# A hand-ordered attention and expert kernel: a new order of the engines' work in a turn, the second normalise on VectorE, the counting on GpSimd, and no products of constants

## The chip, the cores and the metric

The kernel runs on one core of a Trainium2 chip. The metric is device time in microseconds (us) of one execution. The page and the trace come from one profiled execution; the runs beside it were only timed.

## The reference, cut to what matters

64 sequences of 64 tokens, width 128, so 4096 tokens. Two sublayers, each with a residual:

```
x = x + attention(layernorm(x), ctx, ctx)   # 16 heads of 8; |i-j| <= 64 masks nothing at length 64
x = x + ffn(layernorm(x))
```

The ffn normalises once more (with gamma and beta), computes one shared expert for every token and one routed expert of eight, chosen by the largest router logit and weighted by its softmax probability. An expert is `silu(h @ w1.T) @ w2.T` with ternary weights, quantised at run time by the mean of their absolute values.

## The kernel before, in words

`block_program` writes one instruction stream for each engine by hand. Nothing reorders them: an engine takes its instructions in the order in which the Python code issues them, and waits on semaphores.

**Stage one** runs over 16 chunks of 256 tokens in 18 turns (`LATE = NCH + 2`). Each engine has a `body(c, r, k)`, called once for each turn, whose order of calls is what the change rewrites. A chunk passes through several turns. In turn c:

- chunk c+3 is normalised (`normalise`, ScalarE), turned (`turn_x`, TensorE), and projected (`proj_q`, `proj_k`). ScalarE writes the fp16 upper parts (`q_hi`, `k_hi`), VectorE the remainders (`q_lo`, `k_lo`).
- SyncE's queue stores these terms to DRAM with eight DMAs (`store_terms(c + 3)`), and then loads the terms of chunk c+2 in another layout with five (`load_terms(c + 2)`, one for `q_t`, four for `k_t`).
- two tiles of chunk c go through attention. T = 2c and 2c+1 number the tiles. `scores_a` makes scores into two banks, VectorE's `maxima` takes their negated row maxima, `turn_negmax` turns these, ScalarE copies them (`keep_negmaxT`), `scores_st` makes the scores the other way round with the maxima added, ScalarE exponentiates, `attend` multiplies by V, VectorE divides.
- `scores_a` of the first tile of chunk c+1 is made one turn early, in turn c. It is the first user of the terms of chunk c+1, which `load_terms` fetched in turn c-1.
- chunk c-1 gets its output projection (`turn_attn`, `proj_o`), residual and second variance; chunk c-2 its second normalisation (`normalise2`, `turn_n2`, `keep_hT`), its router (`route`), the pick of the expert (`pick_top` to `pick_onehot`), its place (`count`, `place_...`) and the scatter of its rows to DRAM.

There are two buffers (r = c mod 2) of stored and of loaded terms. So `store_terms(c + 3)` first waits until the load of chunk c+1 has landed, since both use the same buffer in DRAM, and `load_terms(c + 2)` waits until `scores_st` has read chunk c's terms for the last time.

`turn_negmax` has three extra products ahead of it (`keep_awake(3)`), of two constants, whose result nobody reads.

Turns 0, 1 and 2 also quantise five blocks of expert weights on VectorE (`quantised`).

**Stage two**, from about 258 us on, runs the experts over 40 tiles of gathered rows in 20 steps. The change does not touch it. Between the stages VectorE computes a table of tiles.

Of the kernel before, what the change touches and what calls it, by code (L numbers as in the profile page):

```python
# [59 lines left out]
def block_program(nc, x_in, ctx_in, wts_in, ffn_in, out):  # L60
# [14 lines left out]
    with ExitStack() as stack:  # L75
# [59 lines left out]
        negmean2 = sb("negmean2", [P, 2])  # L135
        nmr2 = sb("nmr2", [P, 2])
# [6 lines left out]
        onehot = sb("onehot", [P, 2, EXPERTS])  # L143
# [5 lines left out]
        pos8 = sb("pos8", [P, 2, EXPERTS])  # L149
        pos8m = sb("pos8m", [P, 2, EXPERTS])  # L150
        dest = sb("dest", [P, 2, 2], I32)
        token_no = sb("token_no", [P, 2])
# [83 lines left out]
        qk_hi_done = sem("qk_hi_done")  # L236
        qk_lo_done = sem("qk_lo_done")
        v_done = sem("v_done")
        a_done = sem("a_done")
        max_done = sem("max_done")  # L240
        negmax_turned = sem("negmax_turned")
        negmaxT_ready = sem("negmaxT_ready")
        st_done = sem("st_done")
        e_done = sem("e_done")
# [26 lines left out]
        gate_chain = sem("gate_chain")  # L271
        place_chain = sem("place_chain")
# [63 lines left out]
        def _(sp):  # L336
# [20 lines left out]
            def store_terms(c, r, used):  # L357
                if used:
                    sp.wait_ge(terms_loaded[r], twos(c, r, -2) * 5)
                for qk in range(2):  # L360
                    sp.wait_ge(qk_lo_done, c * 2 + 1 + qk)
                    carry_waits(sp)
                    for t in range(4):
                        part = t % 2 if qk == 0 else t // 2
                        sp.dma_start(qk_dram[r, qk, :, t], qk_hl[:, r, qk, part, :]).then_inc(terms_stored[r], 16)  # L365

            def load_terms(c, r, used):
                sp.wait_ge(terms_stored[r], twos(c, r, 0) * 8)
                carry_waits(sp)
                if used:  # L370
                    sp.wait_ge(st_done, (c - 1) * 4)
# [56 lines left out]
        def _(pool):  # L428
            n = [0]

            def then(ins):
# [26 lines left out]
                     (token_no[:, :], [[TILE, 2]], 0, 1),  # L458
# [23 lines left out]
            def scale2(c, k):  # L482
# [5 lines left out]
                pool.wait_ge(rstd2_done, c * 2 + 1)  # L488
                nc.gpsimd.tensor_tensor(nmr2[:, :], negmean2[:, :], rstd2[:, :], ALU.mult).then_inc(rstd2_done, 1)  # L489

            def scatter(c, r, k):
# [4 lines left out]
                pool.wait_ge(row_done, c + 1)  # L496
                carry_waits(pool)
# [4 lines left out]
            def body(c, r, k):  # L502
# [5 lines left out]
                if has(k + 4):  # L508
                    x_scale(c + 4, r, k + 4)
                if has(k - 1):  # L510
                    scale2(c - 1, k - 1)
                if has(k - 2):
                    scatter(c - 2, r, k - 2)
# [19 lines left out]
        def _(pe):  # L533
# [30 lines left out]
            def scores_a(T, r, i, k):  # L564

                if i == 0:
                    pe.wait_ge(terms_loaded[r], k)
                for hh in range(2):
                    if T is not None:
                        pe.wait_ge(max_done, T * 2 - 1 + hh)  # L570
                    for b in range(2):
                        for q in (2 * hh, 2 * hh + 1):
                            t0 = i * TILE + b * S
                            last = mm(A[hh][b * S:(b + 1) * S, (q % 2) * 256:(q % 2 + 1) * 256],  # L574
                                      q_t[:, r, q, t0:t0 + S], k_t[:, r, q, 2 * i + b].rearrange("p m s -> p (m s)"), start=True, stop=True,
                                      skip_group_check=True)
                    last.then_inc(a_done, 1)

            def keep_awake(times):

                for _ in range(times):
                    mm(M2[:, 128:512], identb[:, :], sel[:].rearrange("p a b c -> p (a b c)")[:, 0:384], start=True, stop=True)  # L582

            def turn_negmax(T, i, before_it):
                before_it()
                keep_awake(3)
                pe.wait_ge(max_done, T * 2 + 2)
                tr(M2[:, :].bitcast(BF16)[:, 0:P], negmax[:, i, :], identb[:, :]).then_inc(negmax_turned, 1)

            def scores_st(T, r, i, k):  # L590

                pe.wait_ge(negmaxT_ready, T + 1)
                for hh in range(2):
                    if k >= 1:
                        pe.wait_ge(e_done, T * 2 - 1 + hh)
                    for pr in range(4):
                        pair = 4 * hh + pr
                        q, m = pair // 2, (pair % 2) * 2
                        mm(ST[hh][:, pr * 128:(pr + 1) * 128], sel[:, pair].rearrange("p a b -> p (a b)"), negmaxT[:, i, :],  # L599
# [795 lines left out]
```

## Time and profile before

| | us |
|---|---|
| median of 3 timed runs (lowest, highest) | 350.88 (349.73, 352.66) |
| the profiled execution's own time | 349.57 |
| its span | 347.7 |
| TensorE busy | 265.7 (76%) |
| VectorE busy | 193.5 (56%) |
| ScalarE busy | 181.8 (52%) |
| GpSimd busy | 123.3 (35%) |

The span is from the first to the last recorded instruction; the execution's own time lies 1.9 us above it. Busy shares are averages over both stages. PE is TensorE, DVE is VectorE, ACT is ScalarE, POOL is GpSimd, SPq is SyncE's queue issuing DMAs. PEclk is the granted clock as a share of 2.4 GHz, so 0.50 is the lower of its two levels, 1.2 GHz.

### The profile page before, as it was taken

The numbers are of one execution on the slowest core, as the hardware profiler recorded it, in microseconds if no ns is written. First come the engines' busy times: TensorE is split into PE (matmuls) and PEld (weight loads), VectorE is DVE, ScalarE is ACT, GpSimd is POOL, SyncE is SP. The second block draws the span as 40 slices with busy tenths as digits, with TensorE's granted clock in tenths as the row PEclk, the third lists the DMA queues.
The fourth block names the chain that finished last, engine by engine and source line by source line (L and its number), as shares of the span: only waits on it lengthen the run. The fifth ranks groups of instructions, "written<-read, shape, count | busy, mean of one in ns | idle before, by whom it ended". The sixth has DMA issues, their size and how long they took to land.

```text
span 347.7 us, 10604 instructions
## 1 busy us (share of the span) xinstructions
PE 265.7 (76%) x3493; PEld 222.6 (64%) x3494; DVE 193.5 (56%) x857; ACT 181.8 (52%) x449; POOL 123.3 (35%) x176
## 2 busy tenths in 40 slices
PE   1585996677998989897889888969205979699960
PEld 0383775565777877676778777758203968688850
DVE  4433347566668666774676556645771546455530
ACT  1436065362676667665756656561005857577720
POOL 7910011020452345423523344343110256645562
PEclk9996589896999999999989999975655999999995
DMA  7154665753554345534543562001013334434210
GB/s 237 41 104 140 153 211 173 206 171 77 128 137 122 84 126 132 128 89 109 139 99 102 132 166 58 18 34 44 2 46 108 81 107 121 120 84 125 75 34 0
DMA packets 64496, 37.05 MB, mean 107 GB/s; under 512 B 36782, under 2 KB 59570, under 8 KB 64192
## 3 DMA queue, kind: packets, MB, share of 16 engines
q1 hardware_dynamic: 61632, 30.07, 33.5%
q0 software_dynamic: 2816, 6.37, 5.2%
q8 instruction: 27, 0.44, 0.5%
q14 instruction: 21, 0.17, 0.2%
HBM read 20.60 MB, written 16.33 MB: 106 GB/s over the span
## 4 chain that ended last, share of the span: by engine, by line
PE 38%; SPq 20%; DMA 11%; DVE 10%; issue 9%; ACT 6%; POOL 4%; POOLq 1%; DVEq 0%; ACTq 0%
SPq L365 11%; DMA k_t<-qk_terms 9%; PE bank L801 9%; SPq L374 5%; PE bank L782 3%; PE bank L667 3%; PE bank L787 3%; PE bank L669 2%; PE bank L547 2%; PE bank L632 2%; PE bank L615 2%; PE bank L599 2%; PE bank L603 2%; DVE negmax L1052 2%; PE bank L672 1%
## 5 line engine op out<-in xcount | busy, mean ns | idle before, releaser
L524 POOL DMA_INDIRECT out<-o_rows,o_idx x40 | 39.3, 983 | 48.9 <-DVE o_idx L1348 41.4
L1052 DVE TENSOR_REDUCE negmax<-bank 128x8 bf16<-128x512 f32 x64 | 42.1, 684 | 14.4 <-PE bank L574 14.4
L487 POOL TENSOR_TENSOR rstd<-w2var,minus_half 128x2 f32<-128x2 f32 x16 | 11.2, 697 | 102.8 <-DVE w2var L1094 102.8
L881 ACT ACTIVATE e_t<-bank,lne 128x512 f32<-128x512 f32 x64 | 42.1, 683 | 8.1 <-PE bank L603 8.0
L801 PE MATMUL bank<-t,g 128*128 128x128 f32 (+1 forms) x320 | 40.4, 280 | 0.0
L499 POOL DMA_INDIRECT rows_by_expert<-rows,dest x32 | 32.0, 1001 | 22.5 <-issue 13.9
L615 PE MATMUL bank<-v_t,e_t 128*64 128x18 f32 x1024 | 36.3, 214 | 4.6 <-DVE attn L1064 4.4
L615 PEld LDWEIGHTS bank<-v_t,e_t 128*64 128x64 f32 x1024 | 33.7, 140 | 8.6 <-ACT e_t L881 4.9
L801 PEld LDWEIGHTS bank<-t,g 128*128 128x128 f32 x320 | 37.8, 194 | 0.0
L599 PE MATMUL bank<-negmaxT,sel 128*128 128x128 bf16 x256 | 35.2, 228 | 0.9 <-ACT negmaxT L875 0.8
L603 PE MATMUL bank<-q_t,k_t 128*128 128x64 f16 x512 | 35.3, 199 | 0.0
L603 PEld LDWEIGHTS bank<-q_t,k_t 128*128 128x128 f16 x512 | 33.1, 102 | 0.4
L1338 DVE SCALAR_TENSOR_TENSOR o_part<-bank,in_rows 128x128 f32<-128x128 f32 x40 | 12.2, 346 | 31.0 <-PE bank L801 20.6
L599 PEld LDWEIGHTS bank<-negmaxT,sel 128*128 128x128 bf16 x256 | 26.0, 101 | 1.6 <-ACT negmaxT L875 0.8
L574 PE MATMUL bank<-k_t,q_t 128*64 128x256 f16 x256 | 21.0, 288 | 7.5 <-DMA k_t<-qk_terms 7.5
L470 POOL TENSOR_TENSOR rstd<-veps,minus_half 128x2 f32<-128x2 f32 x16 | 11.4, 715 | 40.0 <-DVE veps L1031 39.9
L963 ACT ACTIVATE h<-bank,wts 128x256 f32<-128x256 f32 x20 | 11.3, 564 | 27.2 <-PE bank L773 26.8
L976 ACT ACTIVATE g<-bank,s 128x128 f32<-128x128 f32 x80 | 22.9, 382 | 0.1
L1040 DVE SCALAR_TENSOR_TENSOR qk_hl<-bank,wts,qk_hl 128x256 f16<-128x256 f32 x16 | 7.8, 484 | 26.9 <-ACT qk_hl L857 26.9
L582 PE MATMUL bank<-sel,identb 128*128 128x384 bf16 x96 | 22.7, 349 | 0.0
L895 ACT ACTIVATE rows<-rows,nmr,rstd 128x128 f32<-128x128 f32 x32 | 14.1, 486 | 15.8 <-POOL nmr L489 15.8
L971 ACT ACTIVATE g<-bank,s 128x256 f32<-128x256 f32 x40 | 16.7, 470 | 8.0 <-PE bank L782 7.4
(166 smaller groups left out, 612.1 us busy)
## 6 DMA issues: line engine op xcount, KB each, us to landing
qk_terms<-qk_hl SPq DMA_DIRECT2D x128, 64.0 KB
in_rows<-rows_by_expert SPq DMA_DIRECT2D x40, 130.0 KB
q_t<-qk_terms SPq DMA_DIRECT2D x16, 256.0 KB
k_t<-qk_terms SPq DMA_DIRECT2D x64, 64.0 KB
w_in<-in_ffn SPq DMA_DIRECT2D x3, 768.0 KB, 5.4
rows_by_expert<-zeros SPq DMA_DIRECT2D x8, 130.0 KB, 2.6
x_all<-in_x SPq DMA_DIRECT2D x1, 1024.0 KB, 6.1
c_t<-in_ctx SPq DMA_DIRECT2D x1, 1024.0 KB, 8.6
```

The lines of the kernel that those rows point to most:

```text
L365: sp.dma_start(qk_dram[r, qk, :, t], qk_hl[:, r, qk, part, :]).then_inc(terms_stored[r], 16)
L499: nc.gpsimd.indirect_dma_start(by_expert, bass.IndirectOffsetOnAxis(ap=dest[:, r, i:i + 1], axis=0), rows[:, r, i, :], None).then_inc(scat ...
L524: nc.gpsimd.indirect_dma_start(out, bass.IndirectOffsetOnAxis(ap=o_idx[:, r, i:i + 1], axis=0), o_rows[:, r, i, :], None, bounds_check=TOK ...
L574: last = mm(A[hh][b * S:(b + 1) * S, (q % 2) * 256:(q % 2 + 1) * 256], q_t[:, r, q, t0:t0 + S], k_t[:, r, q, 2 * i + b].rearrange("p m s - ...
L582: mm(M2[:, 128:512], identb[:, :], sel[:].rearrange("p a b c -> p (a b c)")[:, 0:384], start=True, stop=True)
L599: mm(ST[hh][:, pr * 128:(pr + 1) * 128], sel[:, pair].rearrange("p a b -> p (a b)"), negmaxT[:, i, :], start=True, stop=False, skip_group_ ...
L603: last = mm(ST[hh][:, pr * 128 + b * S:pr * 128 + (b + 1) * S], k_t[:, r, q, 2 * i + b, m:m + 2, :].rearrange("p m s -> p (m s)"), q_t[:, ...
L615: last = mm(AV[64 * b:64 * b + 64, pair * 2 * VW:(pair + 1) * 2 * VW], e_t[:, i, pair // 4, pair % 4, b, :], v_t[:, r, 2 * i + b, pair].re ...
L801: last = mm(o, g32[:, r, w, c, i * TILE:(i + 1) * TILE], wt, start=(c == 0), stop=(c == 1))
L881: fn(e_t[:, i, hh].rearrange("p a b c -> p (a b c)"), ST[hh][:, :], ACT.Exp, bias=lne_col, scale=SCALE).then_inc(e_done, 1)
L976: last = fn(g32[:, r, 1, c, i * TILE:(i + 1) * TILE], F1[r][1][:, c * CH + i * TILE:c * CH + (i + 1) * TILE], ACT.Silu, scale=s1[:, bass.d ...
L1052: v.tensor_reduce(negmax[:, i, 8 * hh:8 * hh + 8], A[hh][:, :].rearrange("p (a b) -> p a b", b=S), X, ALU.max, negate=True).then_inc(max_d ...
```

## The change

The order of calls in the bodies of TensorE, ScalarE and VectorE is rewritten. `scores_a` and `scores_st` now come in halves (`hh` is the bank), placed apart, and each half has semaphores of its own; so have the q and k terms. `scores_a` of the next chunk stands before `turn_x` in the turn instead of behind all projections, and its second half behind them. `k` is projected before `q`. `keep_awake` is gone. `normalise2` moves from ScalarE to VectorE, which takes away the negated means times deviations (`nmr2`) on GpSimd. The running count of seen experts (`seen`) moves to GpSimd, and starts with each region's offset, so that VectorE adds no offset. The token numbers are written by GpSimd. SyncE's body keeps its order: stores, then loads.

```diff
@@ SyncE (order of the body unchanged)
                 for qk in range(2):
-                    sp.wait_ge(qk_lo_done, c * 2 + 1 + qk)
+                    sp.wait_ge((q_lo_done, k_lo_done)[qk], c + 1)
...
                 if used:
-                    sp.wait_ge(st_done, (c - 1) * 4)
+                    for hh in range(2):
+                        sp.wait_ge(st_done[hh], (c - 1) * 2)
@@ GpSimd
-                pool.wait_ge(rstd2_done, c * 2 + 1)
-                nc.gpsimd.tensor_tensor(nmr2[:, :], negmean2[:, :], rstd2[:, :], ALU.mult).then_inc(rstd2_done, 1)
+
+            def add_seen(c, k):
+
+                pool.wait_ge(onehot_done, c + 1)
+                if k >= 1:
+                    pool.wait_ge(seen_done, c)
+                nc.gpsimd.tensor_tensor(seen2[:, :], seen[:, :], onehot_b[:, 0, :], ALU.add).then_inc(seen_chain, 1)
+                pool.wait_ge(seen_chain, c + 1)
+                pool.wait_ge(pos_done, c + 1)
+                nc.gpsimd.tensor_tensor(seen[:, :], seen2[:, :], onehot_b[:, 1, :], ALU.add).then_inc(seen_done, 1)
+
+            def number_tokens(c, r, k):
...
+                nc.gpsimd.iota(rows[:, r, :, TOKEN], pattern=[[TILE, 2]], base=c * CH, channel_multiplier=1,
+                               allow_small_or_imprecise_dtypes=True).then_inc(token_done, 1)
@@ TensorE
-            def keep_awake(times):
-
-                for _ in range(times):
-                    mm(M2[:, 128:512], identb[:, :], sel[:].rearrange("p a b c -> p (a b c)")[:, 0:384], start=True, stop=True)
...
                 if has(k):
-                    scores_st(c * 2, r, 0, k)
-                    scores_a(c * 2 + 1, r, 1, None)
-                if has(k - 1):
-                    attend(c * 2 - 1, 1 - r, 1, k - 1 + 1)
+                    scores_a(c * 2 + 1, r, 1, 0, None)
                 if has(k + 1):
                     proj_v(c + 1, lambda: pe.wait_ge(attnT_ready, c - 1) if has(k - 2)
-                           else pe.wait_ge(qk_lo_done, (c + 3) * 2))
+                           else pe.wait_ge(k_lo_done, c + 3))
+                if has(k - 1):
+                    attend(c * 2 - 1, 1 - r, 1)
+                if has(k):
+                    scores_a(c * 2 + 1, r, 1, 1, None)
+                    scores_st(c * 2, r, 0, 1)
+                    scores_st(c * 2, r, 0, 0)
+                    turn_negmax(c * 2 + 1, 1, lambda: pe.wait_ge(dest_done, c - 2) if has(k - 3)
+                                else pe.wait_ge(negmaxT_ready, c * 2 + 1))
+                if has(k + 1):
+                    scores_a(c * 2 + 2, 1 - r, 0, 1, twos(c, r, 1) * 5)
                 if has(k + 3):
...
                     turn_x(c + 3, 1 - r, k + 3)
...
                 if has(k + 3):
                     proj_k(c + 3, k + 3, lambda: pe.wait_ge(hT_ready, c - 1) if has(k - 2)
                            else pe.wait_ge(v_done, (c + 2) * 2))
+                    proj_q(c + 3, 1 - r)
+                if has(k):
+                    scores_st(c * 2 + 1, r, 1, 1)
+                if has(k + 1):
+                    scores_a(c * 2 + 2, 1 - r, 0, 0, None)
                 if has(k - 2):
                     route(c - 2, lambda: pe.wait_ge(negmaxT_ready, c * 2 + 2) if has(k)
                           else pe.wait_ge(dest_done, c - 2))
-                if has(k):
-                    attend(c * 2, r, 0, k)
-                if has(k + 1):
-                    scores_a(c * 2 + 2, 1 - r, 0, twos(c, r, 1) * 5)
                 if has(k - 1):
...
+                if has(k):
+                    attend(c * 2, r, 0)
...
+                if has(k):
+                    scores_st(c * 2 + 1, r, 1, 0)
@@ ScalarE
             def body(c, r, k):
-                if has(k):
-                    exponentials(c * 2, 0, 2 * k, 0)
-                    exponentials(c * 2, 0, 2 * k, 1)
-                if has(k - 2):
-                    normalise2(c - 2, r)
                 if has(k + 1):
                     keep_v(c + 1, 1 - r, k + 1)
+                if has(k):
+                    exponentials(c * 2, 0, 2 * k, 1)
                 if has(k + 3):
                     keep_xT(c + 3, 1 - r, k + 3)
                 if has(k):
                     keep_negmaxT(c * 2 + 1, 1, k)
-                if has(k + 3):
-                    q_hi(c + 3, 1 - r, k + 3)
+                    exponentials(c * 2, 0, 2 * k, 0)
                 if has(k - 2):
                     keep_hT(c - 2)
...
+                    k_hi(c + 3, 1 - r, k + 3)
+                    q_hi(c + 3, 1 - r, k + 3)
@@ VectorE
+            def normalise2(c, r):
+
+                dve.wait_ge(rstd2_done, c + 1)
+                for i in range(2):
+                    v.tensor_scalar(rows[:, r, i, 0:D], rows[:, r, i, D:2 * D], mv2[:, i, 0:1], rstd2[:, i:i + 1],
+                                    ALU.subtract, ALU.mult).then_inc(n2_done, 1)
...
+                if has(k + 1):
+                    maxima(c * 2 + 2, 0, k + 1, 1)
                 if has(k + 3):
-                    q_lo(c + 3, 1 - r)
+                    k_lo(c + 3, 1 - r)
+                if has(k + 1):
+                    maxima(c * 2 + 2, 0, k + 1, 0)
+                for e in quantised.get(k, ()):
+                    quantise(e)
...
                     pick_top(c - 2)
                     pick_shift(c - 2, k - 2)
                     pick_rank(c - 2)
                 if has(k + 3):
-                    k_lo(c + 3, 1 - r)
+                    q_lo(c + 3, 1 - r)
```

The first place is TensorE in a middle turn. Before, from the products that make new terms (L547 is `proj_q`, L552 `proj_k`) to the first product that waits for loaded terms:

```order
L547 MATMUL bank<-xT,wts 128x256 [waits xT_ready]
L639 MATMUL bank<-ident,rows 128x128 [waits v_done,n2_done]
...
L552 MATMUL bank<-c_t,wts 128x256 [waits hT_ready,c_loaded3]
L646 MATMUL bank<-wts,hT 128x8 [waits negmaxT_ready,hT_ready]
...
L615 MATMUL bank<-v_t,e_t 64x18 [waits attn_done,e_done]
...
L574 MATMUL bank<-k_t,q_t 64x256 [waits max_done,terms_loaded0]
```

And now the same work (L592 is `scores_a`, L561 `turn_x`, L571 `proj_k`, L566 `proj_q`, L611 the first product of a half of `scores_st`, L660 `route`):

```order
L592 MATMUL bank<-k_t,q_t 64x256 [waits max_done1,terms_loaded0]
...
L561 MATMUL bank<-ident,xn 128x128 [waits x2_done,xn_ready]
...
L571 MATMUL bank<-c_t,wts 128x256 [waits hT_ready,c_loaded3]
L566 MATMUL bank<-xT,wts 128x256 [waits xT_ready]
L611 MATMUL bank<-negmaxT,sel 128x128 [waits e_done1,negmaxT_ready]
...
L592 MATMUL bank<-k_t,q_t 64x256 [waits max_done0]
...
L660 MATMUL bank<-wts,hT 128x8 [waits negmaxT_ready,hT_ready]
```

The wait on the loaded terms stood behind both projections of the turn; now it stands ahead of `turn_x` and both.

The second place is VectorE in a middle turn. Now, from the first half of the next chunk's maxima to the q remainder (L1064 is `maxima`, L1057 `k_lo`, L1119 to L1130 the pick, L1052 `q_lo`):

```order
L1064 TENSOR_REDUCE negmax<-bank 128x8 [waits negmax_turned,a_done1]
L1057 SCALAR_TENSOR_TENSOR qk_hl<-bank,wts,qk_hl 128x256 [waits k_hi_done]
L1064 TENSOR_REDUCE negmax<-bank 128x8 [waits negmax_turned,a_done0]
L1119 TENSOR_REDUCE top<-bank 128x2 [waits logits_done]
L1125 TENSOR_TENSOR shifted<-bank,top 128x16 [waits expo_done,pick_chain]
L1130 SCALAR_TENSOR_TENSOR is_top<-shifted,rank 128x16 [waits shifted_done]
L1052 SCALAR_TENSOR_TENSOR qk_hl<-bank,wts,qk_hl 128x256 [waits q_hi_done]
```

Before (L1040 is `q_lo`, L1045 `k_lo`, L1052 `maxima`):

```order
L1040 SCALAR_TENSOR_TENSOR qk_hl<-bank,wts,qk_hl 128x256 [waits qk_hi_done]
L1103 TENSOR_REDUCE top<-bank 128x2 [waits logits_done]
L1109 TENSOR_TENSOR shifted<-bank,top 128x16 [waits expo_done,pick_chain]
L1114 SCALAR_TENSOR_TENSOR is_top<-shifted,rank 128x16 [waits shifted_done]
L1045 SCALAR_TENSOR_TENSOR qk_hl<-bank,wts,qk_hl 128x256 [waits qk_hi_done]
L1119 TENSOR_REDUCE first<-is_top 128x2 [waits pick_chain]
L1052 TENSOR_REDUCE negmax<-bank 128x8 [waits negmax_turned,a_done]
```

The q remainder, which the queue's first store waits for, stood ahead of the pick and of the next chunk's maxima; now it stands behind both.

## Rows read from the trace of the kernel before

**Rows 1.** The page, part 4: shares of the chain that ended last, by line.

```profile
SPq L365 11%; DMA k_t<-qk_terms 9%; PE bank L801 9%; SPq L374 5%; PE bank L782 3%; PE bank L667 3%; PE bank L787 3%; PE bank L669 2%; PE bank L547 2%; PE bank L632 2%; PE bank L615 2%; PE bank L599 2%; PE bank L603 2%; DVE negmax L1052 2%; PE bank L672 1%
```

**Rows 2.** Timeline of SyncE's queue: start, length, engine, line, what, how many.

```profile
126.89 4.59 SPq L365 DMA_DIRECT2D qk_terms<-qk_hl  x8
131.60 0.43 SPq L372 DMA_DIRECT2D q_t<-qk_terms  x1
...
138.21 4.58 SPq L365 DMA_DIRECT2D qk_terms<-qk_hl  x8
...
162.20 4.58 SPq L365 DMA_DIRECT2D qk_terms<-qk_hl  x8
...
174.46 4.61 SPq L365 DMA_DIRECT2D qk_terms<-qk_hl  x8
...
185.24 4.59 SPq L365 DMA_DIRECT2D qk_terms<-qk_hl  x8
```

**Rows 3.** The chain that ended last, from 109 to 175 us: start, length, what.

```profile
134.07 4.05 DMA k_t<-qk_terms
```

**Rows 4.** Timeline of TensorE: in brackets idle time before a row and its releaser.

```profile
65.29 0.63 PE L574 MATMUL bank<-k_t,q_t 128*64 128x256 f16 x8 [2.83 <-DMA k_t<-qk_terms]
...
81.11 1.07 PE L574 MATMUL bank<-k_t,q_t 128*64 128x256 f16 x8 [2.48 <-DMA k_t<-qk_terms]
82.11 0.69 PE L625 MATMUL bank<-ident,attn 128*128 128x128 f32 x2
...
85.08 0.27 PE L599 MATMUL bank<-negmaxT,sel 128*128 128x128 bf16 x1
...
86.79 0.63 PE L574 MATMUL bank<-k_t,q_t 128*64 128x256 f16 x8
...
217.65 0.61 PE L574 MATMUL bank<-k_t,q_t 128*64 128x256 f16 x8
```

**Rows 5.** Stretches: length, then busy us of each engine, TensorE's granted clock, DMA.

```profile
80.00:81.00 1.00, 0.00 (x0) 0.00 (x0) 0.00 (x0) 0.00 (x0) 0.00 (x0) 0.50 0.08 12
```

**Rows 6.** The chain that ended last, at the start of stage one.

```profile
29.21 1.22 PE bank L547 x2
30.44 0.87 PE bank L552 x2
```

**Rows 7.** ScalarE's instructions by line: busy us, mean ns of one, idle before.

```profile
L881 ACT ACTIVATE e_t<-bank,lne 128x512 f32<-128x512 f32 x64 | 42.1, 683 | 8.1 <-PE bank L603 8.0
...
L895 ACT ACTIVATE rows<-rows,nmr,rstd 128x128 f32<-128x128 f32 x32 | 14.1, 486 | 15.8 <-POOL nmr L489 15.8
...
L889 ACT ACTIVATE hT<-bank,wts 128x256 f32<-128x256 f32 x16 | 8.9, 559 | 5.5 <-PE bank L639 5.4
L875 ACT ACTIVATE negmaxT<-bank 128x128 bf16<-128x128 bf16 x32 | 8.8, 275 | 19.3 <-PE bank L588 19.2
...
L840 ACT ACTIVATE xT<-bank 128x256 f32<-128x256 f32 x16 | 6.1, 383 | 2.5 <-PE bank L542 2.1
```

**Rows 8.** Timeline of two turns: GpSimd, TensorE's `route`, and VectorE's pick and quantising.

```profile
83.09 0.42 DVE L1187 TENSOR_TENSOR w_over<-w_abs,thr 128x256 f16<-128x256 f32 x1
...
84.63 0.16 DVE L1135 TENSOR_REDUCE expsum<-expo 128x2 f32<-128x16 f32 x1
...
185.35 0.17 DVE L1103 TENSOR_REDUCE top<-bank 128x2 f32<-128x16 f32 x1 [1.13 <-PE bank L646]
...
185.86 0.48 DVE L1045 SCALAR_TENSOR_TENSOR qk_hl<-bank,wts,qk_hl 128x256 f16<-128x256 f32 x1
...
191.38 0.19 POOL L489 TENSOR_TENSOR nmr<-negmean,rstd 128x2 f32<-128x2 f32 x1
...
233.73 1.02 PE L646 MATMUL bank<-wts,hT 128*128 128x8 f32 x4 [0.66 <-ACT hT L889]
```

**Rows 9.** The page, part 5: instructions by line, TensorE and VectorE.

```profile
L1052 DVE TENSOR_REDUCE negmax<-bank 128x8 bf16<-128x512 f32 x64 | 42.1, 684 | 14.4 <-PE bank L574 14.4
...
L582 PE MATMUL bank<-sel,identb 128*128 128x384 bf16 x96 | 22.7, 349 | 0.0
```

More of the change, by code:

```diff
@@ L562, in proj_v, with scores_a @@
                 last.then_inc(v_proj, 1)
-            def scores_a(T, r, i, k):
-                if i == 0:
+            def scores_a(T, r, i, hh, k):
+                if k is not None:
                     pe.wait_ge(terms_loaded[r], k)
[L568 to L577, printed above, removed]
@@ L579, in keep_awake @@
-            def keep_awake(times):
-                for _ in range(times):
-                    mm(M2[:, 128:512], identb[:, :], sel[:].rearrange("p a b c -> p (a b c)")[:, 0:384], start=True, stop=True)
+                if T >= 1:
+                    pe.wait_ge(max_done[hh], T)
+                for b in range(2):
+                    for q in (2 * hh, 2 * hh + 1):
+                        t0 = i * TILE + b * S
+                        last = mm(A[hh][b * S:(b + 1) * S, (q % 2) * 256:(q % 2 + 1) * 256],
+                                  q_t[:, r, q, t0:t0 + S], k_t[:, r, q, 2 * i + b].rearrange("p m s -> p (m s)"), start=True, stop=True,
+                                  skip_group_check=True)
@@ L608, in attend @@
-            def attend(T, r, i, k):
-                pe.wait_ge(e_done, T * 2 + 2)
-                if k >= 1:
+                if T >= 1:
+                    pe.wait_ge(e_done[hh], T)
+                for pr in range(4):
+                    pair = 4 * hh + pr
+                    q, m = pair // 2, (pair % 2) * 2
+                    mm(ST[hh][:, pr * 128:(pr + 1) * 128], sel[:, pair].rearrange("p a b -> p (a b)"), negmaxT[:, i, :],
+                       start=True, stop=False, skip_group_check=True)
+                    for b in range(2):
+                        t0 = i * TILE + b * S
+                        last = mm(ST[hh][:, pr * 128 + b * S:pr * 128 + (b + 1) * S],
+                                  k_t[:, r, q, 2 * i + b, m:m + 2, :].rearrange("p m s -> p (m s)"), q_t[:, r, q, t0:t0 + S],
+                                  start=False, stop=True, skip_group_check=True)
@@ L612, in attend @@
+                last.then_inc(st_done[hh], 1)
+            def attend(T, r, i):
+                for hh in range(2):
+                    pe.wait_ge(e_done[hh], T + 1)
+                pe.wait_ge(v_done, T // 2 * 2 + 2)
+                if T >= 1:
                     pe.wait_ge(attn_done, T)
@@ L889, in keep_hT @@
                 fn(hT32[:, :], M1[:, 0:CH], ACT.Identity, bias=ln_col[:, 1:2], scale=ln_col[:, 0:1]).then_inc(hT_ready, 1)
-            def normalise2(c, r):
-                act.wait_ge(rstd2_done, (c + 1) * 2)
-                for i in range(2):
-                    fn(rows[:, r, i, 0:D], rows[:, r, i, D:2 * D], ACT.Identity, bias=nmr2[:, i:i + 1],
-                       scale=rstd2[:, i:i + 1]).then_inc(n2_done, 1)
             lne_col = lne[:, 0:1]
@@ L902, in _ @@
             q_hi(0, 0, 0)
-            k_hi(0, 0)
+            k_hi(0, 0, 0)
             normalise(1, 1, 1)
```

209 lines of the change are left out of this document (86 added, 123 removed).

## The prediction

> **What bounds the kernel now.** I read the chain of work that ended last first. By line, its largest pieces in stage one are two lines of SyncE's queue (L365 stores terms, L374 loads them) and the landing of `k_t` [rows 1]; no compute engine comes near them there. Then I read the queue's own timeline [rows 2]. Eight stores begin at 126.89, the five loads at 131.60, and the next eight stores at 138.21: a turn of the queue takes 11.3 us. The last part of it is a wait for the loads to land, 4.05 us after the last was issued [rows 3], since stores reuse the buffer in DRAM that those loads read. Other turns took 12.3 us (162.20 to 174.46) and 10.8 us (174.46 to 185.24). So the queue sets the pace of most turns, and a turn of it lies between 10.8 and 12.3 us.
>
> The third view is TensorE's timeline [rows 4]. The products that wait for loaded terms (L574) were late twice only, at 65.29 and 81.11, by 2.83 and 2.48 us. Everywhere else there was work to do ahead of them, both projections of the turn among it. After the second wait the same eight products took 1.07 us instead of 0.63: the clock had fallen to 0.50, which is 1.2 GHz, while TensorE stood idle [rows 5], and was up again by 86.79, where eight took 0.63 [rows 4].
>
> **The change part by part.**
>
> *The new place of the wait.* This is the term that counts. In turn c, `scores_a` of chunk c+1 needs the terms whose load was issued in turn c-1. TensorE takes work in order, and now `turn_x`, `proj_k` and `proj_q` of chunk c+3 stand behind it. `q_lo` of chunk c+3 follows from `proj_q`, on VectorE even behind the second half of the maxima and the pick. The queue's stores of turn c wait for this `q_lo`, its loads stand behind the stores, and `scores_a` of turn c+1 waits for these loads. That closes a loop once round in each turn:
>
> wait ends, path to `q_lo`, eight stores, five loads, landing, wait ends.
>
> Before, the projections were ahead of the wait, so this loop took two turns and had slack. Now the path to `q_lo` is added to the queue's whole 11.3 us.
>
> The path, at the lower clock (why that, below), each step after the one before:
> - half of `scores_a`: 81.11 to 82.11 is a whole, so 0.50 [rows 4]
> - `turn_x`: two transposes as in L625, 0.69 [rows 4]
> - ScalarE: `keep_xT` 0.38, `keep_negmaxT` 0.28, an exponential 0.68, `keep_hT` 0.56, together 1.90 [rows 7]. `proj_k` writes the bank that `keep_hT` reads, so all four count
> - `proj_k` 0.87, `proj_q` 1.22 [rows 6]
> - half of `scores_st`: 85.08 to 86.79 is a whole, so 0.86 [rows 4]
> - the other half of `scores_a` 0.50, then `route` 1.02 [rows 8]; the maximum beside it takes 0.68 [rows 9] and is done sooner
> - pick and remainder, from 185.35 to the end of the one at 185.86: 0.99 [rows 8]
>
> Together 8.55, say 8.6 us. A turn then takes 8.6 + 11.3 = 19.9 us. Everything else of the turn (rest of attention, output projection, counting) runs in the queue's 11.3 us: TensorE stands idle for several us before each wait.
>
> The sum over the turns, A(k) being the time at which `scores_a` of the next chunk starts in turn k:
> - A(1): 65.3 before [rows 4]. Turn 0's `q_lo` now has two quantisings ahead of it, each 1.54 (83.09 to 84.63 [rows 8]), 3.1 in all, part of which the first, slow stores take up. Between 0 and 3.1 I take 1.5: 66.8
> - A(2): no pick in turn 1, but two quantisings. Path 0.50 + 0.69 + 1.90 + 0.87 + 1.22 + 0.86 + 0.50 + 0.68 + 3.1 + 0.5 = 10.8; A(2) = 66.8 + 10.8 + 11.3 = 88.9
> - A(3): one quantising more than later turns, 88.9 + 21.4 = 110.3
> - A(13): ten turns of 19.9, 309.3
> - A(14): the loads of turn 13 have no stores ahead, and wait for the last half of `scores_st` instead. At least the path to the end of `route` (7.6) and the loads with their landing (131.60 to 138.21, 6.6 [rows 2]), 14.2; at most 19.9. `turn_attn`, `attend` and `proj_o` stand between, so I take 18: 327.3
>
> Before, A(14) was at 217.65 [rows 4]. The rest of stage one, the table and stage two stay as they are, so the change costs 109.7 us: 349.57 + 109.7 = **459 us**, against the profiled execution's own time. The median of the runs shown is 1.3 us above that, which I leave out.
>
> *Clock.* The level in the path follows from [rows 5]: 2.48 us of idleness were enough, and the idleness forecast here is longer, in each turn. If TensorE had the upper clock, its steps (4.97 us, and `turn_x`) would halve, the maximum would end later than `route`, and the path be 6.0 instead of 8.6.
> The Trainium skill (TensorE: Matmul & The Clock Gate, Part 1) says that throttled is the default and activity releases it. By that rule, the trace agrees. It speaks against taking away `keep_awake`, too.
>
> *Products of constants gone.* 96 products of 0.349 us busy [rows 9]. They stood ahead of waits for the maxima. They hid under the queue's turn before and hide under its longer one now: 0. If nothing covered them it would be a gain of up to 22.7 us, all of their busy time.
>
> *Second normalise on VectorE.* Two instructions of 0.486 us leave ScalarE in each turn [rows 7], two come to VectorE. No row shows them there; the bounds are 0.16 (a small one [rows 8]) and 0.48 (the remainder, 256 wide [rows 8]), nearest the middle, 0.3. They stand ahead of the wait, in time that is idle: 0. Without cover 0.6 a turn, 10 us in all.
>
> *GpSimd.* `nmr2` (0.19 [rows 8]) goes, two additions and an iota of about that size come, in an engine that is 35% busy. The pick, offset and token instructions that VectorE loses (six of about 0.16 a turn) stood behind `q_lo`, outside the path. Together 0; without cover a gain of 1 us a turn, or a loss of 0.6.
>
> *Landing.* 4.05 us, measured with this traffic. I keep it; the queue's turn of 10.8 and 12.3 bound it.
> The Trainium skill (DMA: Bandwidth & Descriptors, Anatomy of one DMA) gives about 2.0 us fixed and bytes at 436 GB/s, for GpSimd's path, so about 2.15 for 64 KB; the row here shows nearly twice that. By the page the estimate would be 1.9 us less in each of 13 turns, 434 us.
>
> **The rivals.**
>
> *The clock does not stay low.* TensorE works on in the queue's shadow, and may come back to the upper level early in the path. For it: it was back within 5.7 us at 86.79. Against: it was idle before that for less time than it will be. The path is 6.0 in 13 turns, 34 us less: 425 us. A return half way gives 442.
>
> *Only the loads close the loop.* If the queue were late with loads, not stores: wait ends, last half of `scores_st` (about 11), loads and landing 6.6, 17.6 a turn, so 2.3 x 12 = 28 less, 431 us. Against: stores take 4.6 behind `q_lo`, longer than what TensorE needs from there to `scores_st`.
>
> *The loop does not close, and it is faster.* If the `q_lo` of a turn is done by the time the queue's previous loads have landed, the queue's own turn stays the bound, and with less work on TensorE and VectorE every turn goes at the shortest one seen, 10.8. From 81.11 to 217.65 there are 12 turns of 11.4 on average; 0.6 less in each gives 7 us, 342 us. It decides by one thing: whether the path starts ahead of the landing. For it, waits of TensorE before were short. Against it, the order of TensorE's stream, which nothing rearranges.
>
> *Contention.* The queue's turn at 12.3 gives 1.0 more in 12 turns, 471; with a whole turn at the lower clock becoming long enough to delay `scores_a`, up to 480.
>
> **How the numbers follow.** Forecast (loop closed by the stores, lower clock for most of the path) 0.55; clock back early or not fallen 0.27; loads alone 0.04; contention 0.08; the loop does not close 0.06, of which faster by over 1% 0.04 and within 1% 0.02. One per cent, 3.5 us, is about what a measurement of this kernel can tell from no change. Nothing in between: slower 0.94. The range takes in the clock rival at 425 and the queue's bounds (453 to 471) with contention: 418 to 480. The last case lies outside it, and the tails of the others.
>
> **What would show it.** In the profile after: TensorE's L592 waits for the landing of `k_t` in each of turns 2 to 14, by 3 us or more; turns of 18 to 21 us; the queue's stores begin right behind `q_lo` (L1052), not right behind a landing; the chain of waits goes landing, L592, ScalarE, `proj_q`, `q_lo`, L362, L372 in each turn; granted clock 0.50 behind each wait; stage two as before. I am wrong if L592 does not wait, if stores start at a landing as before, or if `q_lo` ends before `scores_a` starts.

## The result, and the profile after

The changed kernel takes 453.13 us (median of 10 runs, 449.24 to 457.38), the kernel before 351.07 us (10 runs, 347.42 to 354.65): a ratio of 1.2905, 95% interval 1.2839 to 1.297. The forecast was 459, with a range of 418 to 480. The profiled execution of the change took 456.07 us, 3 us above its median, and is one that the chip ran a little slower, which shows in stage two.

The page after, parts 2 (TensorE's clock), 4 and 5; the row of part 4 answers to [rows 1]:

```profile
PEclk9975866685567565555886669565965559998996
...
DMA k_t<-qk_terms 11%; SPq L362 10%; PE bank L822 6%; SPq L372 6%; PE bank L592 5%; PE bank L571 4%; PE bank L566 3%; PE bank L629 3%; ACT e_t L905 3%; PE bank L660 3%; PE bank L611 2%; PE bank L561 2%; PE bank L615 2%; PE bank L803 2%; PE bank L681 2%
...
L592 PE MATMUL bank<-k_t,q_t 128*64 128x256 f16 x256 | 36.3, 379 | 63.7 <-DMA k_t<-qk_terms 63.7
```

The same three pieces as before lead the chain (L822 is the stage-two product that was L801, L362 the stores, L372 the loads), but behind these and the loads now come L592 (`scores_a`), L571 (`proj_k`), L566 (`proj_q`), L660 (`route`): TensorE's part of the path to `q_lo`. The products that wait for loaded terms wait 63.7 us in all. In the kernel before L574 waited 7.5.

The queue's timeline after, which answers to [rows 2]:

```profile
173.88 4.60 SPq L362 DMA_DIRECT2D qk_terms<-qk_hl  x8
178.66 0.36 SPq L370 DMA_DIRECT2D q_t<-qk_terms  x1
179.05 2.65 SPq L372 DMA_DIRECT2D k_t<-qk_terms  x4
193.65 4.61 SPq L362 DMA_DIRECT2D qk_terms<-qk_hl  x8
```

A turn of 19.8 us where it was 11.3. And what the queue waits for, in the view of waits of the change:

```profile
SPq L301 <- DVE qk_hl L1052: 147.8, 14, 12.1
```

L1052 is `q_lo`. The stores no longer wait for a landing at all. In the kernel before they did, in 11 turns:

```profile
SPq L304 <- DMA k_t<-qk_terms: 32.5, 11, 3.9
```

One turn of the chain of waits after, from the landing to the next stores (some pieces of one product each are left out):

```profile
181.02 4.03 DMA k_t<-qk_terms
...
185.10 0.64 PE bank L592 x4
185.74 0.63 PE bank L561 x2
...
186.85 0.68 ACT e_t L905
187.53 0.47 ACT hT L913
...
188.13 1.19 PE bank L571 x2
189.32 0.85 PE bank L566 x2
...
191.03 0.57 PE bank L592 x4
191.60 0.97 PE bank L660 x4
...
192.59 0.19 DVE top L1119
...
193.18 0.41 DVE qk_hl L1052
...
193.65 0.54 SPq L362
```

That is the loop as forecast, step by step: landing, wait ends at 185.10, `q_lo` ends at 193.6, stores from 193.65, and by 204.64 the next landing lets L592 go. Path 8.5, queue 11.0. Over the ten turns from 105.90 to 304.80, by the starts of L592 and the ends of L1052, the path took 8.1 to 8.5 us (mean 8.4) and the queue's part 11.1 to 12.2 (mean 11.5). All of the turn shown went by with the clock at 0.50, by the view of stretches (columns as in [rows 5]):

```profile
185.10:193.60 8.50, 7.16 (x46) 5.06 (x47) 2.81 (x8) 2.91 (x7) 0.00 (x0) 0.50 0.00 0
193.60:204.60 11.00, 8.88 (x129) 8.13 (x127) 6.04 (x26) 3.89 (x9) 4.87 (x9) 0.50 0.47 122
```

The places A(k) are where L592 stands idle ahead of itself in TensorE's timeline after:

```profile
64.68 0.64 PE L592 MATMUL bank<-k_t,q_t 128*64 128x256 f16 x4 [8.07 <-DMA k_t<-qk_terms]
...
84.10 0.64 PE L592 MATMUL bank<-k_t,q_t 128*64 128x256 f16 x4 [4.80 <-DMA k_t<-qk_terms]
...
105.90 0.64 PE L592 MATMUL bank<-k_t,q_t 128*64 128x256 f16 x4 [6.20 <-DMA k_t<-qk_terms]
...
304.80 0.64 PE L592 MATMUL bank<-k_t,q_t 128*64 128x256 f16 x4 [3.97 <-DMA k_t<-qk_terms]
...
318.30 0.64 PE L592 MATMUL bank<-k_t,q_t 128*64 128x256 f16 x4
```

From 105.90 to 304.80 ten turns went by, 19.89 us each. There are 13 waits, in turns 1 to 13, of 2.2 to 8.1 us. In turn 14, at 318.30, L592 does not wait.

### The profile page after: what moved, and what is told of

It is laid out like the page before. It is cut to its first block, busy times and chain, and to the rows that moved or that the text cites. A ratio compares the mean times of both kernels' runs of the same rounds, so it can differ in the third digit from the quotient of the medians.

```text
span 454.3 us, 10502 instructions
## 1 busy us (share of the span) xinstructions
PE 309.9 (68%) x3397; PEld 259.8 (57%) x3398; DVE 210.3 (46%) x776; ACT 168.6 (37%) x417; POOL 129.2 (28%) x208
## 4 chain that ended last, share of the span: by engine, by line
PE 42%; SPq 18%; DMA 13%; ACT 8%; issue 8%; DVE 7%; POOL 2%; POOLq 0%; ACTq 0%; DVEq 0%
DMA k_t<-qk_terms 11%; SPq L362 10%; PE bank L822 6%; SPq L372 6%; PE bank L592 5%; PE bank L571 4%; PE bank L566 3%; PE bank L629 3%; ACT e_t L905 3%; PE bank L660 3%; PE bank L611 2%; PE bank L561 2%; PE bank L615 2%; PE bank L803 2%; PE bank L681 2%
## 5 line engine op out<-in xcount | busy, mean ns | idle before, releaser
L1064 DVE TENSOR_REDUCE negmax<-bank 128x8 bf16<-128x512 f32 x64 | 44.2, 691 | 90.7 <-PE bank L592 90.7
L592 PE MATMUL bank<-k_t,q_t 128*64 128x256 f16 x256 | 36.3, 379 | 63.7 <-DMA k_t<-qk_terms 63.7
L592 PEld LDWEIGHTS bank<-k_t,q_t 128*64 128x64 f16 x256 | 11.8, 134 | 68.0 <-DMA k_t<-qk_terms 65.9
L629 PE MATMUL bank<-v_t,e_t 128*64 128x18 f32 x1024 | 47.2, 241 | 5.0 <-ACT e_t L905 2.5
L629 PEld LDWEIGHTS bank<-v_t,e_t 128*64 128x64 f32 x1024 | 44.9, 180 | 9.9 <-issue 6.5
L905 ACT ACTIVATE e_t<-bank,lne 128x512 f32<-128x512 f32 x64 | 43.4, 684 | 11.1 <-PE bank L615 10.3
L615 PE MATMUL bank<-q_t,k_t 128*128 128x64 f16 x512 | 47.3, 223 | 0.0
L611 PE MATMUL bank<-negmaxT,sel 128*128 128x128 bf16 x256 | 47.3, 261 | 0.0
L615 PEld LDWEIGHTS bank<-q_t,k_t 128*128 128x128 f16 x512 | 44.2, 121 | 4.3 <-issue 3.3
L822 PE MATMUL bank<-t,g 128*128 128x128 f32 (+1 forms) x320 | 43.4, 293 | 0.0
L822 PEld LDWEIGHTS bank<-t,g 128*128 128x128 f32 x320 | 40.9, 207 | 0.0
L515 POOL DMA_INDIRECT rows_by_expert<-rows,dest x32 | 32.4, 1013 | 19.8 <-POOL rows L503 13.8
L861 ACT ACTIVATE xT<-bank 128x256 f32<-128x256 f32 x16 | 6.1, 383 | 76.7 <-PE bank L561 76.7
L611 PEld LDWEIGHTS bank<-negmaxT,sel 128*128 128x128 bf16 x256 | 29.9, 117 | 5.3 <-issue 4.1
L571 PE MATMUL bank<-c_t,wts 128*128 128x256 f32 x32 | 18.0, 664 | 21.1 <-ACT hT L913 14.7
L1331 DVE SCALAR_TENSOR_TENSOR o_part<-bank,in_rows 128x128 f32<-128x128 f32 x40 | 12.3, 347 | 34.3 <-PE bank L822 23.0
L1057 DVE SCALAR_TENSOR_TENSOR qk_hl<-bank,wts,qk_hl 128x256 f16<-128x256 f32 x16 | 7.7, 484 | 40.5 <-ACT qk_hl L884 40.5
L892 ACT ACTIVATE v_t<-bank 64x256 f32<-64x256 f32 x32 | 12.7, 398 | 34.4 <-PE bank L629 28.9
L468 POOL TENSOR_TENSOR rstd<-veps,minus_half 128x2 f32<-128x2 f32 x16 | 11.5, 722 | 40.9 <-DVE veps L1043 40.5
```

Of the source, the lines that this page charges most:

```text
L515: nc.gpsimd.indirect_dma_start(by_expert, bass.IndirectOffsetOnAxis(ap=dest[:, r, i:i + 1], axis=0), rows[:, r, i, :], None).then_inc(scat ...
L571: mm(M1[:, 0:CH], wT[:, 1, :], c_t[:, c], start=True, stop=True).then_inc(k_proj, 1)
L615: last = mm(ST[hh][:, pr * 128 + b * S:pr * 128 + (b + 1) * S], k_t[:, r, q, 2 * i + b, m:m + 2, :].rearrange("p m s -> p (m s)"), q_t[:, ...
L629: last = mm(AV[64 * b:64 * b + 64, pair * 2 * VW:(pair + 1) * 2 * VW], e_t[:, i, pair // 4, pair % 4, b, :], v_t[:, r, 2 * i + b, pair].re ...
L822: last = mm(o, g32[:, r, w, c, i * TILE:(i + 1) * TILE], wt, start=(c == 0), stop=(c == 1))
L905: fn(e_t[:, i, hh].rearrange("p a b c -> p (a b c)"), ST[hh][:, :], ACT.Exp, bias=lne_col, scale=SCALE).then_inc(e_done[hh], 1)
```

## The experiments

The theory to test: the wait on loaded terms now stands ahead of the work that makes the next terms, on TensorE and through it on VectorE, and that closes a loop of path, stores, loads and landing once in each turn. Its rivals: other parts of the change cost the time; the clock does; the reuse of a buffer in DRAM does.

### e1_opened: the loop opened in the new order

```diff
 TensorE
-                if has(k + 1):
-                    scores_a(c * 2 + 2, 1 - r, 0, 1, twos(c, r, 1) * 5)
                 if has(k + 3):
                     ... turn_x, turn_n2, proj_k, proj_q, scores_st ...
                 if has(k + 1):
+                    scores_a(c * 2 + 2, 1 - r, 0, 1, twos(c, r, 1) * 5)
                     scores_a(c * 2 + 2, 1 - r, 0, 0, None)
 VectorE
-                    maxima(c * 2 + 2, 0, k + 1, 1)
                     k_lo(c + 3, 1 - r)
+                    q_lo(c + 3, 1 - r)
+                    maxima(c * 2 + 2, 0, k + 1, 1)
                     maxima(c * 2 + 2, 0, k + 1, 0)
                     ... pick ...
-                    q_lo(c + 3, 1 - r)
```

> The change with one thing undone: both halves of scores_a of the next chunk stand behind both projections (and half of scores_st) on TensorE, and q_lo stands right behind k_lo on VectorE, ahead of the next chunk's maxima and the pick. All other parts of the change stay. Loop theory: q_lo no longer follows from the wait on loaded terms, so the queue's own turn of 10.8 to 12.3 us is the bound again: 340 to 355 us, stores start at a landing as before. Rival (other parts of the new order cost much of it: second normalise on VectorE, GpSimd's counting, ScalarE's order, the missing products of constants): stays above 400 us.

Measured: 379.60 us (4 runs), ratio to before 1.0794 (1.0711 to 1.0877). So moving three calls gives back some 73 of the 102 us, and both expectations missed: the loop is most of it, and the new order costs about 28 us more by itself. Its queue takes turns of 11.5 to 16.0 us, 13.7 on average from 80.73 to 217.27, and no longer waits at landings either:

```profile
SPq L301 <- DVE qk_hl L1051: 60.0, 11, 9.4
```

### e2_pe_only: only TensorE's half of that

```diff
 TensorE as in e1_opened; VectorE as in the change
```

> The change with scores_a moved behind the projections on TensorE, but VectorE's order left: q_lo still stands behind the next chunk's maxima and the pick. Loop theory: the loop is still closed, but its path is short: two maxima 0.7 each, k_lo 0.5, pick and q_lo 1.0, start of the products 0.4, so 3.3 us and a turn of 14.6 us. About 12 turns of 5.2 us less than the 19.8 of the change: 390 us (380 to 400). Rival (only TensorE's order closes the loop): 340 to 355 us. Rival (the wait's place does not matter): 450 us.

Measured: 396.12 us (2 runs), ratio 1.1264 (1.118 to 1.1348). Here the loop is still closed, over the maxima and the pick, on a shorter path. The time lies in the upper part of the forecast of 380 to 400, and the queue's turns are 15.4 us (134.42 to 149.82 for its stores) where 14.6 were expected. VectorE's order holds 16 us beside TensorE's.

### e3_before_early: the loop closed in the kernel before

```diff
 TensorE, kernel before
+                if has(k + 1):
+                    scores_a(c * 2 + 2, 1 - r, 0, twos(c, r, 1) * 5)
                 if has(k + 3):
                     ...
                     turn_x(c + 3, 1 - r, k + 3)
...
-                if has(k + 1):
-                    scores_a(c * 2 + 2, 1 - r, 0, twos(c, r, 1) * 5)
```

> The kernel before with one thing done: scores_a of the next chunk is moved ahead of turn_x on TensorE. VectorE, ScalarE and the queue are as before. Loop theory: this alone closes the loop. Path at least 3.3 us to q_lo, and k_lo comes later than the four q stores, 1 us or more; at the lower clock 2 us on top. A turn of 15.5 to 17.5 us, so 404 to 430 us. Rival (the long turn needs the whole new order): under 360 us.

Measured: 405.59 us (2 runs), ratio 1.1533 (1.1451 to 1.1615), at the low end of what was expected. One call moved in the old kernel costs 54 us. TensorE now waits for the landing in 13 turns, 43.3 us in all. Two of these in its timeline, which answer to those of [rows 4]:

```profile
161.63 0.89 PE L574 MATMUL bank<-k_t,q_t 128*64 128x256 f16 x8 [2.66 <-DMA k_t<-qk_terms]
...
177.36 1.07 PE L574 MATMUL bank<-k_t,q_t 128*64 128x256 f16 x8 [3.27 <-DMA k_t<-qk_terms]
```

15.7 us from the one to the other. This and e1 show the cause from both sides.

### e4_loads_first: the stores taken out of the loop

```diff
 SyncE
-                if has(k + 3):
-                    store_terms(c + 3, 1 - r, True)
                 if has(k + 2):
                     load_terms(c + 2, r, True)
+                if has(k + 3):
+                    store_terms(c + 3, 1 - r, True)
```

> The change, but the queue issues the five loads of a turn before its eight stores. Loop theory: the loop then runs over the last half of scores_st instead of q_lo and the stores: wait, 11.0 to 11.7 us of work to the end of scores_st, loads and landing 6.5 us, a turn of 17.6 to 18.2 us, 430 us (425 to 437). Rival (the stores are not in the loop): 450 us. If the clock comes back too, 395 us.

Measured: 395.91 us (2 runs), ratio 1.1257 (1.1178 to 1.1337). The stores were in the loop: even the slow turns, at the low clock, are 2 to 3 us shorter than the change's 19.9. The time is that of the last sentence: the clock came back too, in about every other turn. Two turns by the view of stretches, each from the end of the wait to the end of `scores_st`:

```profile
167.20:178.60 11.40, 9.83 (x88) 7.97 (x88) 4.81 (x16) 4.63 (x12) 1.38 (x4) 0.55 0.21 54
184.30:192.20 7.90, 6.35 (x88) 5.10 (x88) 4.65 (x17) 3.78 (x11) 1.12 (x3) 0.93 0.28 79
```

The same 88 products in 11.4 us at the low level and in 7.9 near the high one. Loads follow at once, so the turns are 17.1 and 13.9 us (167.23 to 184.31 to 198.21 for L592). Of the twelve from 74.22 to 258.80 six took 16.8 to 17.6 us and six 12.8 to 14.8. They alternate up to 198.21; then two slow ones and two fast ones follow each other.

### e5_filled: the idle time filled

```diff
 TensorE
             def turn_negmax(T, i, before_it):
                 before_it()
+                for _ in range(16 if i == 1 else 0):
+                    mm(M2[:, 128:512], identb[:, :], sel[:].rearrange("p a b c -> p (a b c)")[:, 0:384], start=True, stop=True)
```

> The change with 16 products of constants put ahead of the first turn_negmax of each turn, into the time in which TensorE stands idle before it waits for loaded terms. Clock theory: the lower clock on the path is what TensorE's idleness costs; with the idle time filled the clock stays up, the path shrinks from 8.5 to 6.0 us, a turn from 19.8 to 17.3 us, 420 us (415 to 430). Rival (the products of constants do not raise the clock, or come too early for it): 450 us, and more if they delay scores_a.

Measured: 444.74 us (2 runs, 440.21 and 449.28; no interval). The time lies between the two expectations, much nearer the rival's 450. In TensorE's timeline every other turn behaves as the clock theory says:

```profile
182.89 0.41 PE L592 MATMUL bank<-k_t,q_t 128*64 128x256 f16 x4 [3.57 <-DMA k_t<-qk_terms]
...
199.50 3.56 PE L600 MATMUL bank<-sel,identb 128*128 128x384 bf16 x16
202.90 0.22 PE L603 MATMUL bank<-identb,negmax 128*128 128x128 bf16 x1
203.05 0.41 PE L592 MATMUL bank<-k_t,q_t 128*64 128x256 f16 x4
...
214.10 2.76 PE L600 MATMUL bank<-sel,identb 128*128 128x384 bf16 x16
216.71 0.22 PE L603 MATMUL bank<-identb,negmax 128*128 128x128 bf16 x1
220.34 0.41 PE L592 MATMUL bank<-k_t,q_t 128*64 128x256 f16 x4 [3.42 <-DMA k_t<-qk_terms]
```

From 182.89 to 203.05 a turn of 20.2 us: it starts behind 3.57 us of idleness, and the clock is low in most of its path (0.57 from 182.90 to 191.00). Late, as it is, its 16 products reach up to the next wait, which takes no time. The turn after them runs its path at 1.00 and takes 17.3 us, the expected value. But being shorter on TensorE it is done with its 16 products early, stands idle for 3.42 us, and the next path is slow again. So the clock in the path is worth about 2.9 us a turn, and a fixed number of products does not hold it. The turns also differ in which of the two buffers they use, by the same rhythm. Whether that matters was not tested by itself; in e4 two slow turns follow each other from 198.21, one with each buffer, at a clock of 0.53 and 0.58.

### e6_before_no_awake: the products of constants alone

```diff
 TensorE, kernel before
-                keep_awake(3)
```

> The kernel before without its 96 products of constants, nothing else changed. My sum priced this at 0: hidden under the queue's turn, 349 to 352 us. Rival one (they are in TensorE's way): 3 to 8 us less. Rival two (they hold the clock up between the turns): 5 to 20 us more, with stretches at 0.50 in the turns.

Measured: 354.10 us (10 runs) beside 352.04; ratio 1.002 (0.9956 to 1.0083). Priced right at 0. It may be two effects that cancel: in its profiled execution (357.66 us) TensorE is busy for 112.9 us from 81 to 218 us at a mean granted clock of 0.89, where before it was 123.2 us at 0.97 (81.1 to 217.6).

### e9_parts_only: the parts without the order

```diff
 helpers as in the change; keep_awake(3) kept
 bodies of TensorE, ScalarE and VectorE in the order of the kernel before,
 with normalise2(c - 2, r) on VectorE behind x_eps
```

> All of the change but its order and the removal of the products of constants: second normalise on VectorE (right behind the maxima at the start of a turn), counting and token numbers on GpSimd, no offset instruction; the order of calls on all engines as in the kernel before. My sum priced these parts at 0 under the queue's turn: 346 to 353 us. Rival (the second normalise on VectorE delays q_lo or turn_n2, since it now takes 1 us there): 355 to 365 us.

Measured: 350.34 us (10 runs), ratio 0.9972 (0.9935 to 1.001). The second normalise on VectorE, GpSimd's counting and the missing offset cost and gain nothing that these runs can tell. The 102 us are the order's, with the products of constants gone: by e6 that is worth nothing in the old order, and in the whole new order three products alone were not put back (e5 put in 16, e11 put back three in the opened order).

### e11_opened_awake: the clock in what e1 left

```diff
 e1_opened
             def turn_negmax(T, i, before_it):
                 before_it()
+                keep_awake(3)
```

> e1_opened (new order with scores_a behind the projections and q_lo ahead of maxima and pick) with the three products of constants ahead of each turn_negmax put back. If the 28 us by which e1 stays above the kernel before are mostly the lower clock (0.50 to 0.87 in its turns): 355 to 365 us. If they are the new order's waits (turn_n2 for the second normalise, proj_k for keep_hT): 375 us or more.

Measured: 377.28 us (2 runs, 373.25 and 381.31), e1_opened 379.60. The mean granted clock of the span rose from 0.82 to 0.88 in the profiled executions and the time hardly moved: 371.4 us of span for 374.7. Two runs 8 us apart leave room for a few us, but what e1 has left is not mainly the clock.

### e13_opened_n2_early: the new order's chain over the second normalise

```diff
 VectorE, e1_opened
                     maxima(c * 2 + 1, 1, k, 0)
+                if has(k - 2):
+                    normalise2(c - 2, r)
                     maxima(c * 2 + 1, 1, k, 1)
                     ... x_moments, x_aggregate, x_eps ...
-                if has(k - 2):
-                    normalise2(c - 2, r)
```

> e1_opened with the second normalise between the two maxima at the start of a VectorE turn, where VectorE waits 0.85 us, instead of behind the statistics of chunk c+4. In e1 TensorE waits 1.3 us a turn for it ahead of turn_n2 and 0.8 for keep_hT behind it. If the rest of e1's 28 us is the new order's own chain of work through these, about 1.3 us in 14 turns go: 360 us (355 to 368). Rival (another chain, over exponentials and attend, is as long): 375 us or more.

Measured: 366.30 us (2 runs), ratio 1.0442 (1.035 to 1.0535). These are the rows of e1_opened's TensorE timeline that it rests on:

```profile
159.56 0.44 PE L653 MATMUL bank<-ident,rows 128*128 128x128 f32 x2 [1.28 <-DVE rows L1110]
...
160.74 0.88 PE L571 MATMUL bank<-c_t,wts 128*128 128x256 f32 x2 [0.75 <-ACT hT L912]
```

In the new order `turn_n2` and `proj_k` follow on the second normalise and on `keep_hT`; in the old one a whole `scores_st` stood between the two. Doing the normalise earlier gave 13 of the 28 us, and in six turns the stores wait for a landing again (16.8 us). What the other 14 are was not tried.

### e14_after_three: the buffer in DRAM

```diff
-    qk_dram = nc.dram_tensor("qk_terms", (2, 2, 4, 4, 32, CH), F16).ap()
+    qk_dram = nc.dram_tensor("qk_terms", (3, 2, 4, 4, 32, CH), F16).ap()
...
-                if used:
-                    sp.wait_ge(terms_loaded[r], twos(c, r, -2) * 5)
+                if used and c >= 3:
+                    sp.wait_ge(terms_loaded[1 - r], twos(c - 3, 1 - r, 0) * 5)
 (and qk_dram[c % 3, ...] in stores and loads)
```

> The change with three buffers of terms in DRAM instead of two, so that the queue's stores no longer wait for the landing of the load just issued. Loop theory: in the change the stores never wait for that landing, they wait for q_lo; nothing moves, 450 us (446 to 458). Rival (reuse of the buffer in DRAM is what paces the change, as it paced the kernel before): 400 us or less.

Measured: 455.75 us (2 runs), ratio 1.2992 (1.2867 to 1.3118). Nothing moves beyond the spread of the runs: the resource that paced the old kernel is not what paces the new one.

### e10_parts_three and e12_parts_three_no_awake: the kernel before with that wait gone

```diff
 e9_parts_only with three buffers, as in e14_after_three; e12 also without keep_awake(3)
```

> e9_parts_only (order of the kernel before, second normalise on VectorE, counting on GpSimd, products of constants kept) with three buffers of terms in DRAM. If the kernel before is paced by the queue's turn (stores wait for the landing), this takes the landing out of it: the queue's turn falls from 11.3 to 12.3 to about 8 us, and TensorE's own turn of about 10.7 us is next: 0.7 less in 12 turns, 338 to 345 us. Rival (the landing was hidden by TensorE's turn anyway): no change, 350 us.

> e10_parts_three without the products of constants. If TensorE now sets the pace and the clock stays up: 1.0 us less in each turn than e10, 330 us. Rival (the idle time brings the clock down): as e10 or above it, with stretches below 0.9 in the turns.

Measured: e10 347.28 us (6 runs), ratio to before 0.9861 (0.979 to 0.9932); e12 352.94 us (6 runs), no ratio could be given. e10 is the one version here that is faster than both kernels, by 1.4% over the kernel before (0.7 to 2.1%), less than expected. Its queue:

```profile
126.67 4.58 SPq L362 DMA_DIRECT2D qk_terms<-qk_hl  x8
...
137.77 4.58 SPq L362 DMA_DIRECT2D qk_terms<-qk_hl  x8
...
148.89 5.01 SPq L362 DMA_DIRECT2D qk_terms<-qk_hl  x8
```

Turns of 11.1 us in its profiled execution (351.97 us), steadier than the 10.8 to 12.3 of [rows 2], but not 10.7. In its view of waits the queue waits for `q_lo` (35.0 us), no longer for landings: the old order's own work sets the pace. For e12 the gain expected from fewer products did not come; by the medians it is 5.7 us behind e10. Its trace sides with the rival: between 93.8 and 199.4 us five turns took 11.1 to 11.2 us at a granted clock of 1.00, and four took 12.2 to 12.8 at 0.79 to 0.94, where the four turns of e10 that I read all took 11.1 at 1.00. How much of the 5.7 us that makes is not shown, as the runs of e12 spread from 344.44 to 356.53 us.

## Why the prediction was right, and where it was off

*The loop.* Right, and shown from both sides (e1, e3). 19.9 us a turn forecast, 19.89 measured. That the two agree to 0.01 is luck: the path was 0.2 shorter than forecast (8.6, mean 8.4 measured) and the queue's part 0.2 longer (11.3, mean 11.5).

*The signs.* Turns of the queue of 19.2 to 20.6 us from 73.38 to 293.34, stores right behind `q_lo`, and the chain came as named. Two did not come as said: the waits of turns 4 and 8 were 2.2 us and not 3 or more, and turn 14 had none.

*The landing.* The prediction has it 4.05 us after the last load was issued. [rows 3] is the landing of the third of the four loads of `k_t`, issued by 134.03; the last was issued by 135.25 and the stores began 3.0 us later. The queue's turn was taken whole, so the sum does not change. The same piece was 4.03 and 2.99 us in two turns of the change, and from the end of the last issue to L592 it was 1.95 to 3.86 us in its 13 waits. The estimate of 2.15 from the figures of the Trainium skill (DMA: Bandwidth & Descriptors, Anatomy of one DMA), which the page gives for GpSimd's path, is less than 12 of these 13.

*What paced the kernel before.* The prediction said the queue. The queue did wait for landings, but e10 took that wait away and won only 3 us over e9 (347.28 for 350.34), with turns still at 11.1: the engines' own work was nearly as long.

*Where L574 waited before.* The prediction said that it was late twice only. The view of waits of the kernel before counts five times, 7.5 us in all: beside the two in [rows 4] there were 0.81 and 0.90 us at 162.15 and 174.41 and one shorter. No term rested on the count.

*The first turns.* A(1) 64.7 for 66.8, A(2) 84.1 for 88.9, A(3) 105.9 for 110.3. Turns 0 and 1 were 2.1 and 2.7 us shorter than summed, turn 2 was 0.4 longer. In turn 1 the two quantisings took the 3.1 us put in for them; shorter was the path ahead of them up to the last maximum, 4.4 us (64.68 to 69.12) where 6.5 were summed. Turn 1 has no `keep_hT`, so `proj_k` ran at 65.73, right behind `turn_x`, and ScalarE's 1.90 us were not in the path.

*Turn 13.* The largest of the mis-sized terms: 18 us forecast from A(13) to A(14), 13.5 measured (304.80 to 318.30). The prediction called 14.2 the least. It kept the path with its projections, but turn 13 has none, since there is no chunk 16. Their two products and what follows on them, ScalarE's and VectorE's parts, fall away. The loads went out from 312.85 to 315.99 and TensorE did not wait for them; it was busy for all of the 13.5 us, at a clock of 0.50. There its own work sets the length, and not the loop.

*The rest.* By the places A(k) alone the forecast would have been 349.57 + (318.30 - 217.65) = 450.2. The profiled execution took 456.07; 4.8 of the 5.9 us between lie in stage two, which the change does not touch (360.67 to the end after, 258.86 to the end before): 93.6 us at a mean granted clock of 0.85, 88.8 at 0.88. So A(14) was forecast 9.0 us too late, and 5.9 us that the sum put at nothing hid most of that: 459 for 456.07 is in part luck.

*The clock.* Right that it would be low in the path: over the 8.5 us behind each wait the mean granted clock was 0.50 in nine of 13 turns and 0.60 to 0.63 in four. It stayed at 0.50 for the whole of a turn at times. e5 and e4 price it: 17.3 against 20.2 us in e5, 7.9 against 11.4 for the same products in e4. From 105.9 to 304.8 us the mean granted clock was 0.64. The Trainium skill (TensorE: Matmul & The Clock Gate, Part 1) says that activity releases the throttle. The turns of e5 agree, which are slow behind 3.4 to 3.9 us of idleness; 13 us of e1_opened, busy throughout and still at 0.50, do not (last section). The prediction took that rule to speak against removing `keep_awake`: by e6, taking the products of constants from the kernel before cost no measurable time.

*What was priced at 0.* Right: e6 for the products of constants, e9 for the second normalise, GpSimd and the offset. The second normalise took 0.42 us an instruction on VectorE in the change and 0.34 in e9; I had taken 0.3 between 0.16 and 0.48.

*The rivals.* Loads alone closing the loop I put at 431 us as a variant of the forecast; made real by e4 it is 396, with the clock up in about half of its turns; the slow half, 16.8 to 17.6 us, fits the 17.6 of that rival. That the loop does not close was wrong, and e1 shows that its price, 342, was wrong too: with the loop open the new order takes 380. The late second normalise is 13 us of that (e13), and 14 are unexplained. I had looked at the order only as far as the loop and not asked how long the new turn is without it.

## What to carry to other kernels

In streams that engines take in order, ask of each wait for a transfer whether the work that feeds the next transfer stands ahead of it or behind it. Behind it, the transfer's whole time and the work's whole time add up in each turn, however idle each engine looks. A loop that costs little in busy time shows as an idle time of several us before the same line in every turn, and as a queue that waits for an engine where it used to wait for a landing. And when such a loop is opened, sum the new order's own chain as well before promising the old time back.

## What the runs showed of the hardware that I had not expected

TensorE's clock can stay low under full load: in e1_opened it was 0.50 from 120 to 133 us, with TensorE busy for all of the 13 us, and in the change for the 13.5 us of turn 13.

```profile
120.00:133.00 13.00, 13.00 (x162) 11.31 (x161) 7.54 (x28) 5.08 (x12) 3.58 (x7) 0.50 0.37 93
133.00:146.00 13.00, 10.01 (x176) 8.12 (x173) 9.47 (x37) 7.90 (x20) 4.54 (x10) 0.97 0.31 84
```

The next stretch, with 3 us of idleness, ran at 0.97. And a loop over a wait can make two kinds of turns alternate, slow and fast, with the same calls in both (17.1 and 13.9 us in e4, 20.2 and 17.3 in e5), so one turn read from a trace may not be the mean of the kernel.
